# A fused Perceiver block: the second attention's values are turned on VectorE and TensorE instead of through memory, and the rounding of the down weights moves between engines

### What does this kernel compute?

```
x = x + xattn(layernorm(x), ctx, ctx, mask)   # 16 heads of 32; q/k/v/o 512 x 512 with bias
x = x + attn(layernorm(x))
      # q, k, v = (x @ w.T + b).reshape(b, 16, 64, 32): plain reshape, so a "head" is
      #   four rows of x, each cut in 16 tokens of 32; q and k turned by rot_cos[64], rot_sin[64]
      # p = softmax(q k^T / sqrt(32)); o = p v; transposed, reshaped, @ wo.T + bo
x = x + down(silu(gate(x)) * up(x))           # 512 -> 2048 -> 512
      # each of the three: rows rounded to 127 steps of their own maximum,
      # weights to round(w / mean|w|) clipped to -1..1
```

### What was edited?

- Values: VectorE turns the 128 x 512 values in 32 x 32 blocks (`vT`), 32 small products with pieces of the identity bring each block to its partitions in PSUM, and ScalarE and VectorE copy two of the four banks each into `v2`. The transfers to and from memory are gone; the load of the output weights moves ahead, as nothing stands before it.
- Order on TensorE: the scores come between the second and the third partial product of the values; the four small products for the row mean come after that third part; k's first partial product starts on the first half of the turned rows.
- Keys: the gain is multiplied into the key weights (GpSimd, before their split) and the key bias (VectorE, first thing in the tail) and no longer into the key rows.
- Down weights: ScalarE rounds all four quarters, 0 and 1 ahead of the square root, 2 behind it, 3 behind the four SiLUs. VectorE clips 0 to 2 in one run after its half of the `hqT` copy, GpSimd clips 3. VectorE has none of it between the attention's output and the residual add.
- The third block of the gated rows is rounded by ScalarE, which does 1, 2 and 3, not by GpSimd.

```diff
-ROUNDED_ON_ACT = {(0, 0), (0, 1), (0, 2), (0, 3), (1, 0), (2, 2), (2, 3)}
+ROUNDED_ON_ACT = {(0, 0), (0, 1), (0, 2), (0, 3), (1, 0), (2, 0), (2, 1), (2, 2), (2, 3)}
-ON_ACT, ON_POOL = (1, 3), (2,)
+ON_ACT = (1, 2, 3)
...
         def pe_tail(pe):
...
-            for k in range(KC):
-                mm = pe.matmul(y_mean_at, oT[:, k, :], wo_mean[:, 1, k:k + 1], start=(k == 0), stop=(k == KC - 1))
-            mm.then_inc(y_done, 1)
-            pe.wait_ge(hT_ready, 2)
-            pe_project_split(pe, 4, "k", qkv_done["k2p"])
+            pe_project_split(pe, 4, "k", qkv_done["k2p"], first=True)
             for bank, cols in zip(Q_BANKS, D_HALVES):
                 pe_project_split(pe, bank, "q", qkv_done["q2p"], cols)
-            pe_project_split(pe, 6, "v", qkv_done["v2p"])
-
+            pe_project_split(pe, 6, "v", qkv_done["v2p"], parts=range(2))
             pe.wait_ge(qk_turned, 3)
...
+            pe_project_split(pe, 6, "v", qkv_done["v2p"], parts=range(2, 3))
+            for k in range(KC):
+                mm = pe.matmul(y_mean_at, oT[:, k, :], wo_mean[:, 1, k:k + 1], start=(k == 0), stop=(k == KC - 1))
+            mm.then_inc(y_done, 1)
             for half in range(2):
-                pe_warm(pe, 4 if half else 5, 4)
-                if half:
-                    pe.wait_ge(v_biased, 1)
+                pe_warm(pe, 5 if half else 2, 5)
                 pe.wait_ge(exp2_done, half + 1)
...
+            pe.wait_ge(v_swapped, 1)
+            for i in range(B):
+                for qq in range(2):
+                    for par in range(2):
+                        at = RH * (B * (2 * qq + par) + i)
+                        for j in range(4):
+                            rows, to = slice(DK * j, DK * j + DK), DK * (2 * i + qq)
+                            mm = pe.matmul(PS[S * par:S * par + S, 4 + j, to:to + DK],
+                                           vT[rows, at:at + RH, :].rearrange("p r c -> p (r c)"), ident[rows, rows],
+                                           start=True, stop=True)
+            mm.then_inc(v_turned, 1)
+            pe.wait_ge(pT2_ready, 1)
             pe_weight_sum(pe, 2)
-            pe.wait_ge(v2_loaded, 16 * 2 * B)
+            for e in ("act", "dve"):
+                pe.wait_ge(v2_ready[e], 1)
...
+        def copy_values(name, eng):
+            eng.wait_ge(v_turned, 1)
+            eng.wait_ge(pv_done, 2 * G)
+            j = 2 * ("act", "dve").index(name)
+            for i in range(B):
+                ins = copy(name, eng, v2[:, i, 2 * j:2 * j + 4, 0:DK].rearrange("p (j q) d -> p j q d", q=2),
+                           PS[:, 4 + j:6 + j, 2 * DK * i:2 * DK * i + 2 * DK].rearrange("p j (q d) -> p j q d", d=DK))
+            ins.then_inc(v2_ready[name], 1)
...
         def act_tail(act):
...
+            copy_values("act", act)
             for half in range(2):
                 act.wait_ge(o2_turned, half + 1)
...
             act_table(act, 3, ACT.Sqrt)
+            act_round(act, 2, 0)
+            act_round(act, 2, 1)
+            act_sqrt(act, 2)
             act_round(act, 2, 2)
-            act_sqrt(act, 2)
...
             act_table(act, 4, ACT.Silu)
-            act_round(act, 2, 3)
...
+            act_round(act, 2, 3)
             act.wait_ge(gquant_step, 4)
             for m in ON_ACT:
...
         def dve_tail(dve):
+            def by_gain(row):
+                return row.rearrange("p (c d) -> p c d", d=DK), gain[:, :].unsqueeze(1).to_broadcast([P, NC, DK])
+            dve.wait_ge(k_gained, KC)
+            dve.wait_ge(bias_loaded["k"], 16)
+            tokens, factor = by_gain(bias["k"][:, :])
+            dve.tensor_tensor(tokens, tokens, factor, ALU.mult).then_inc(k_gained, 1)
             dve.wait_ge(x_centred, 3)
...
-            dve.tensor_tensor(tokens, tokens, gain[:, :].unsqueeze(1).to_broadcast([P, NC, DK]), ALU.mult).then_inc(k_gained, 1)
...
-            dve.wait_ge(bias_loaded["v"], 16)
-            dve.wait_ge(qkv_done["v2p"], 1)
-            norm_bias(v_row[:, :], 6, bias["v"][:, :]).then_inc(v_biased, 1)
...
+                if half == 0:
+                    dve.wait_ge(bias_loaded["v"], 16)
+                    dve.wait_ge(qkv_done["v2p"], 1)
+                    norm_bias(v_row[:, :], 6, bias["v"][:, :]).then_inc(row_biased, 1)
+            dve.wait_ge(y_done, 3)
+            dve.tensor_scalar(y_mean[:, :], y_mean_at, x_mean[:, 1:2], None, ALU.add).then_inc(mean_ready, 1)
+            dve.wait_ge(row_biased, 4)
+            dve.transpose(vT[:, :, :].rearrange("p r c -> p c r"),
+                          v_row[:, :].rearrange("p (c r) -> p c r", r=DK)).then_inc(v_swapped, 1)
             dve_total(dve, 2)
+            copy_values("dve", dve)
             dve_mean(dve, 2)
...
-            for q in range(2):
-                dve_ternary(dve, 2, q)
             dve.wait_ge(o_added, 1)
...
-            for q in range(2, QUARTERS):
+            for q in range(QUARTERS - 1):
                 dve_ternary(dve, 2, q)
...
-            sp.wait_ge(v_biased, 1)
-            sp.dma_start(v_scratch, v_row[:, :]).then_inc(v_stored, 16)
-            sp.wait_ge(v_stored, 16)
-            v_keys = v_scratch.rearrange("r d -> (r d)").rearrange("(q a i t d) -> a t i q d", a=2, i=B, t=S, d=DK)
-            for par in range(2):
-                for i in range(B):
-                    sp.dma_start(v2[S * par:S * par + S, i, :, 0:DK],
-                                 v_keys[par, :, i]).then_inc(v2_loaded, 16)
             load_projection("o", aw_o)
...
         @block.gpsimd
...
+            pool.wait_ge(aw_loaded["k"], 16)
+            for k in range(KC):
+                tokens = aw["k"][:, k, :].rearrange("p (c d) -> p c d", d=DK)
+                pool.tensor_tensor(tokens, tokens, gain[:, :].unsqueeze(1).to_broadcast([P, NC, DK]),
+                                   ALU.mult).then_inc(k_gained, 1)
...
-            for m in ON_POOL:
-                part = gated[:, m * BANK:(m + 1) * BANK]
-                pool.tensor_scalar(part, part, qs2[:, 0:1], MAGIC, ALU.mult, ALU.add).then_inc(g_rounded[m], 1)
+            e, count = rounded(2, QUARTERS - 1)
+            pool.wait_ge(w_rounded[e], count)
+            last = tern(2, QUARTERS - 1)
+            pool.wait_ge(tern_ready, 3 * QUARTERS - 1)
+            pool.tensor_scalar(last, last, -1.0, 1.0, ALU.max, ALU.min).then_inc(tern_ready, 1)
```

More of the change, by code:

```diff
@@ L93 @@
 HQ_BANKS = (5, 7)
-PV_BANKS, OT_BANKS = (1, 3), (5, 6)
+TURNED_BANKS, PV_BANKS, OT_BANKS = (0, 3), (1, 3), (5, 6)
 XO_BANKS, O_BANKS, Q_BANKS, DOWN_BANKS = (2, 7), (4, 7), (7, 5), (4, 6)
-ON_ACT, ON_POOL = (1, 3), (2,)
+ON_ACT = (1, 2, 3)
 WARM = 10
@@ L262, in build @@
         q_row, k_row = t.put("q_row", [P, D]), t.put("k_row", [P, D])
-        q2, k2 = t.put("q2", [P, DK, NC]), t.put("k2", [P, DK, NC])
+        q2, k2, vT = t.put("q2", [P, DK, NC]), t.put("k2", [P, DK, NC]), t.put("vT", [P, DK, NC])
         gated = Area(gated_at, t.at).put("gated", [P, FF])
@@ L272, in build @@
         gq, gqT = over_p2.put("gq", [P, FF], BF16), over_p2.put("gqT", [P, FF // P, R], BF16)
-        v_scratch = nc.dram_tensor("v_scratch", [R, D], F32).ap()
         wk_loaded = [sem(f"wk_loaded{i}") for i in range(len(WK_PIECES))]
@@ L310, in build @@
         bias_loaded = {n: sem("bias_loaded_" + n) for n in bias}
-        y_done, h_turned, hT_ready, hT_lo_ready = (sem(n) for n in ("y_done", "h_turned", "hT_ready", "hT_lo_ready"))
+        y_done, h_turned, hT_lo_ready = (sem(n) for n in ("y_done", "h_turned", "hT_lo_ready"))
+        hT_ready = {e: sem("hT_ready_" + e) for e in ("act", "dve")}
         wo_centred, x_centred, mean_ready = (sem(n) for n in ("wo_centred", "x_centred", "mean_ready"))
         qkv_done = {n: sem(n + "_done") for n in ("v2p", "q2p", "k2p")}
-        v_biased, v_stored, v2_loaded, v2_ones = (sem(n) for n in ("v_biased", "v_stored", "v2_loaded", "v2_ones"))
+        v_swapped, v_turned, v2_ones = (sem(n) for n in ("v_swapped", "v_turned", "v2_ones"))
+        v2_ready = {e: sem("v2_ready_" + e) for e in ("act", "dve")}
         row_biased, qk_turned = sem("row_biased"), sem("qk_turned")
@@ L326, in build @@
         h3_rounded = [sem(f"h3_rounded{h}") for h in range(2)]
-        g_rounded = [sem(f"g_rounded{m}") for m in range(FF // BANK)]
+        g_rounded = {e: sem("g_rounded_" + e) for e in ("act", "dve")}
         gqT_ready = {e: sem("gqT_ready_" + e) for e in ("act", "dve")}
         down_done, out_ready, stored = sem("down_done"), sem("out_ready"), sem("stored")
-        total_at = [PS[:, bank, 2 * HG * S:2 * HG * S + 1] for bank in (WB, WB)] + [PS[:, 7, 0:1]]
-        y_mean_at = PS[:, 2, 0:1]
+        total_at = [PS[:, bank, 2 * HG * S:2 * HG * S + 1] for bank in (WB, WB)] + [PS[:, 0, 0:1]]
+        y_mean_at = PS[:, 7, 0:1]
         def batch_cols(rows, b):
@@ L485, in pe_project, with pe_project_split @@
             mm.then_inc(done, 1)
-        def pe_project_split(pe, bank, name, done, cols=slice(0, D)):
```

(54 more changed lines are left out.)

### What does the profiler show before the change?

One profiled execution on the slowest core, in us unless ns is written; L12 is line 12 of the kernel. 1 busy time (PEld: TensorE's weight loads), 2 busy tenths in 40 slices (PEclk: granted clock), 3 DMA queues, 4 the chain that ended last, 5 costly groups with the idle time before them and its releaser, 6 DMA issues.

```text
span 279.6 us, 5721 instructions; the slowest of 8 cores (273.0 to 279.6 us)
## 1 busy us (share of the span) xinstructions
PE 260.2 (93%) x2415; PEld 197.6 (71%) x2415; DVE 164.1 (59%) x357; ACT 146.8 (53%) x185; POOL 51.7 (18%) x44
## 2 busy tenths in 40 slices
PE   5997899999999999999999989997999997697996
PEld 1875876798666888887778776786877885573344
DVE  1456565963448663424673556779824488099582
ACT  3456495894223583610679953595521567351741
POOL 1020010000000000000015202223460761591010
PEclk9599999999999999999999999999999999669799
DMA  5899996000104040306995021844927596510001
GB/s 127 225 266 269 300 360 213 1 1 13 64 2 150 2 150 3 97 2 195 311 352 175 25 75 77 301 151 155 328 72 279 166 300 252 148 43 0 2 0 38
DMA packets 14281, 39.77 MB, mean 142 GB/s; under 512 B 3760, under 2 KB 7600, under 8 KB 10800
## 3 DMA queue, kind: packets, MB, share of 16 engines
q1 hardware_dynamic: 14256, 39.41, 44.5%
HBM read 38.88 MB, written 0.52 MB: 141 GB/s over the span
## 4 chain that ended last, share of the span: by engine, by line
PE 65%; DVE 9%; ACT 8%; DMA 7%; SPq 6%; issue 4%; DVEq 0%
PE PS L346 14%; PE PS L347 12%; PE PS L351 12%; PE PS L413 6%; PE PS L398 5%; DMA wk_raw<-in_xw_k 5%; PE PS L437 4%; PE PS L586 3%; PE PS L494 3%; ACT prob L706 2%; SPq L1144 2%; SPq L1133 2%; DMA v<-v_scratch 1%; PE PS L456 1%; ACT probT L681 1%
## 5 line engine op out<-in xcount | busy, mean ns | idle before, releaser
L346 PE MATMUL PS<-c_hi,wk_hi 128*128 128x512 f32 (+2 forms) x128 | 46.8, 372 | 4.3 <-ACT c_hi L692 2.5
L347 PE MATMUL PS<-c_hi,wk_lo 128*128 128x512 f32 (+2 forms) x128 | 44.4, 353 | 0.0
L346 PE MATMUL PS<-wv_hi,c_hi 128*128 128x512 f32 (+1 forms) x104 | 43.0, 413 | 0.0
L347 PE MATMUL PS<-wv_hi,c_lo 128*128 128x512 f32 (+1 forms) x104 | 41.2, 396 | 0.0
L351 PE MATMUL PS<-c_lo,wk_hi 128*128 128x512 f32 (+2 forms) x128 | 34.6, 352 | 0.0
L346 PEld LDWEIGHTS PS<-c_hi,wk_hi 128*128 128x128 f32 x128 | 25.1, 196 | 12.9 <-issue 4.6
L836 DVE CUSTOM_DVE_ANT_0 prob<-PS,nmask,nmax 128x402 f32<-128x402 f32 x48 | 27.7, 632 | 10.4 <-PE PS L398 10.2
L351 PE MATMUL PS<-wv_lo,c_hi 128*128 128x512 f32 (+1 forms) x104 | 32.6, 395 | 0.0
L634 ACT ACTIVATE v_sb<-PS 128x512 f32<-128x512 f32 (+1 forms) x20 | 11.9, 597 | 36.9 <-PE PS L351 36.8
L413 PE MATMUL PS<-ident,prob 128*128 128x128 f32 (+1 forms) x208 | 25.4, 273 | 2.9 <-DVE probT L686 1.6
L706 ACT ACTIVATE prob<-prob,nmax 128x1608 f32<-128x1608 f32 x16 | 26.2, 1636 | 3.4 <-DVE nmax L836 3.4
(11 more groups left out here) (197 smaller groups left out, 395.5 us busy)
## 6 DMA issues: line engine op xcount, KB each, us to landing
c_raw<-in_ctx SPq DMA_DIRECT2D x8, 512.0 KB, 6.0
gate_in<-in_w_gate SPq DMA_DIRECT2D x4, 1024.0 KB, 19.7
up_in<-in_w_up SPq DMA_DIRECT2D x4, 1024.0 KB, 9.2
down_in<-in_w_down SPq DMA_DIRECT2D x4, 1024.0 KB, 12.3
up_in<-in_w_gate SPq DMA_DIRECT2D x3, 1024.0 KB, 7.2
raw_first<-in_w_up SPq DMA_DIRECT2D x2, 1024.0 KB, 5.5
raw_keys<-in_w_up SPq DMA_DIRECT2D x2, 1024.0 KB, 7.8
c_raw<-in_ctx SPq DMA_DIRECT2D x4, 322.0 KB, 6.0
```

The source lines that it names most:

```text
L346: pe.matmul(psum, lh, rh, start=(half == 0 and i == 0), stop=False)
L347: pe.matmul(psum, ll, rh, start=False, stop=False)
```

### How fast was the old version?

| | before |
|---|---|
| time, median of 3 runs | 284.04 us (281.97 to 284.6) |
| profiled execution: time | 281.36 us |
| its span, slowest core (5) | 279.6 us |
| spans of cores 0 to 7 | 276.2, 273.3, 276.4, 274.5, 274.3, 279.6, 273.0, 277.4 us |
| granted TensorE clock, mean, cores 0 to 7 | 0.981, 0.981, 0.981, 0.974, 0.975, 0.963, 0.987, 0.969 |
| busy on core 5: PE, DVE, ACT, POOL | 93%, 59%, 53%, 18% |
| DMA | 39.77 MB, mean 142 GB/s |

### Faster or slower?

Slower: a run takes 1.7% more time than it did.

The changed kernel is slower: 287.79 us (median of 4 runs, 287.64 to 288.3) against 283.45 us before; the ratio is 1.017, with a 95% interval of 1.014 to 1.021. A second set of runs on another chip gave 286.76 against 281.36 us, 1.019 (1.011 to 1.027).

The account below looks back on a forecast made before the run. The prediction took the tail as a serial chain with no engine the limit and the slowest core setting the time. Its terms summed to about 3 us on either kind of core, giving 281.0 us, range 279.2 to 283.4.

Parts of the forecast that it names:

- a clip on GpSimd beside VectorE's last roundings: End of the tail: named as a cost, together with a third gated block for ScalarE to round, 0.3 us.
- The values on chip, 2.5 us on ordinary cores: Attention, core 0: 3.1 us of DMA wait before the value products goes; products and copies cost about 0.6, leaving 2.5.
- Nothing from the values on a late core: Attention, core 5: late down sums delay the exponentials; the new pieces fill the 1.0 us wait, give or take 0.4.
- VectorE's roundings off the path, 1.9 us on a late core, under 1 us elsewhere: Behind attention: without two roundings VectorE adds the projection's second half sooner, 1.9 us on core 5, under 1 on core 0.
- The root was forecast 2.7 us sooner: Square root on core 0, at 252.86 us before: about 2.7 us sooner, though ScalarE's two roundings (1.9 us each) precede it.
- The clock in the feed-forward, up to 1 us: Core 5: a shorter wait between warming products and feed-forward may keep TensorE's clock up, worth up to 1 us.
- The way to the other side that was named: Tail: key bias scaling waits for a late load, ScalarE's roundings delay the square root; ends at 285 us. Slower: 0.07.

### Why was the prediction wrong?

The forecast was 281.0 us, 2 to 3 us faster. The kernel took 287.8 us, outside the range, and became slower.

**The main cause.** The change gives the clip of the last quarter of the down weights to GpSimd, behind ScalarE's last rounding, and so beside VectorE's rounding of the gated rows. There it takes 7.08 us, and VectorE's 128 x 512 rounding, 0.49 us alone, is held for 6.9 us, on the chain that ends last. With that one clip moved to VectorE, where it takes 0.68 us, the kernel took 278.5 us, and the kernel before 282.5 beside it. With a clip of the same size added on GpSimd that nothing waits for, it took 285.5, and the rounding was held for 6.88 us again. The hold is thus between the two engines and not in the data. The Trainium skill, "SBUF — State Buffer", section "Who interferes with whom", states that VectorE and GpSimd share a port pair as an exclusive lock, that a VectorE `tensor_scalar` in a two-port mode takes it, and that the loser blocks for the whole instruction. By that rule the trace agrees: 6.88 us held for a GpSimd instruction of 7.08 us, 1.69 for one of 1.90.

**The step that failed** is the term "a clip on GpSimd beside VectorE's last roundings", which with a third gated block on ScalarE was put at 0.3 us. With a clip added on GpSimd for which nothing waits, the kernel was 7.0 us slower; the third gated block costs next to nothing (with the clip on VectorE the last stage took 9.74 us on core 0, 9.64 before). Two things were wrong in the term. It has no length for the clip, and no row of the kernel before has a clip on GpSimd: its scaling of the same number of elements takes 1.98 us on core 0, but max and min cost 7.08 where multiply and add cost 1.90. And it was priced as a small slow-down of VectorE, when the profile of the kernel before already showed a hold. In its timeline of core 5, VectorE's clip of a down quarter takes 2.35 and 2.27 us while GpSimd scales the quarters:

```profile
244.51 8.31 POOL L1124 TENSOR_SCALAR down_in<-down_in,wscale 128x2048 f32<-128x2048 f32 x3
...
247.59 2.35 DVE L981 TENSOR_SCALAR tern_down<-tern_down 128x2048 bf16<-128x2048 bf16 x1
...
251.10 2.27 DVE L981 TENSOR_SCALAR tern_down<-tern_down 128x2048 bf16<-128x2048 bf16 x1
```

The same operation on core 0 before, where GpSimd was done with its last quarter at 239.62 + 8.79 = 248.41 us:

```profile
239.62 8.79 POOL L1124 TENSOR_SCALAR down_in<-down_in,wscale 128x2048 f32<-128x2048 f32 x4 [1.57 <-DVE wscale L961]
246.61 2.35 DVE L981 TENSOR_SCALAR tern_down<-tern_down 128x2048 bf16<-128x2048 bf16 x1
250.12 0.69 DVE L981 TENSOR_SCALAR tern_down<-tern_down 128x2048 bf16<-128x2048 bf16 x1
```

**The values on chip, 2.5 us on ordinary cores.** The step: the value products, which waited 3.1 us behind their last other input for the reload through memory, wait for small products and copies instead. The size was about right: with the trip through memory put back into the changed kernel (with the clip on VectorE) it was 2.7 us slower. It was read from core 0 alone, though: the wait from the turned weights to the value products fell there from 3.1 to 0.8 us, and over the eight cores its median fell from 2.6 to 0.8. The way there was partly another. On core 0 the exponentials are 2.1 us nearer to the value products, and the products and projection behind them are 2.4 us shorter, because TensorE's granted clock stayed at 1.00 from 240 to 260 us where it had been 0.83.

**Nothing from the values on a late core.** The step: where the down weights land late, the exponentials are late too, and the new pieces fill the time that the reload took. The new pieces took 1.1 us behind the turned weights, as the old wait had (1.0), and that was forecast. But the turned weights themselves came 1.0 us later behind the exponentials (5.41 us, 4.39 before), so the value products stood 6.51 us behind the exponentials instead of 5.37. The granted clock was 0.50 from 240 to 246 us in both kernels, after TensorE had waited for the exponentials (2.0 us, 2.7 before). At this level the first four turns of the weights took 1.12 us instead of 0.66, and a fifth warming product (0.43 us) stands ahead of the other four turns.

**VectorE's roundings off the path, 1.9 us on a late core, under 1 us elsewhere.** This held on the late core: from the end of the output projection to the transposes of the quantised rows it took 4.72 us instead of 6.59. On core 0 it became 0.3 us longer (5.21 for 4.92), and the reason is the same hold as in the main cause, in small: VectorE's 128 x 512 `h` comes due while GpSimd still scales the last down quarter (until 243.75 + 7.83 = 251.58 us), and takes 0.96 us instead of 0.48. Core 0 after, then before:

```profile
243.75 7.83 POOL L1159 TENSOR_SCALAR down_in<-down_in,wscale 128x2048 f32<-128x2048 f32 x4 [1.84 <-DVE wscale L989]
...
250.91 0.96 DVE L1096 TENSOR_SCALAR h<-x_res,mv 128x512 f32<-128x512 f32 x1
```

```profile
252.74 0.48 DVE L1061 TENSOR_SCALAR h<-x_res,mv 128x512 f32<-128x512 f32 x1
```

So it is on seven of the eight cores; only on core 6, where `h` starts 0.7 us behind GpSimd's end, it takes 0.48. ScalarE's two roundings did hold the square root back, by 0.4 us on core 0, but off the chain: it was done at 251.58 us, and VectorE, busy with `h` and the maximum, used it at 252.50. The root was forecast 2.7 us sooner; counted from the first residual add of the tail it came 4.7 us sooner (26.74 us for 31.47), as the stages ahead of it gained more than the 2.5 us.

**The clock in the feed-forward, up to 1 us.** It was worth more: on a late core the 32 gate and up products took 7.08 us instead of 8.76, as the granted clock from 260 to 264 us was 1.00 instead of 0.59. Before, TensorE had stood still for 1.8 us between the last warming product and the transposes; now the warming products reach up to them. On core 0 the stage gained 0.9 us from ScalarE having no rounding ahead of the SiLUs.

**The way to the other side that was named** (key bias ahead of the residual add, and the held square root, 285 us) was not it. On the slowest core the load of the bias made VectorE wait 1.3 us, and its first half add came about 0.3 us late (2.38 us behind the start of the projection, 2.08 before; 0.7 late on cores 3 and 4), but on all eight cores the second half came on time, 3.7 us behind that start as before. The square root stayed off the chain, as said above.

Taken together, the terms other than the clip were forecast at about 3.3 us and measured at 4.0 us (282.5 to 278.5); the clip's 7 us outweighed them. That these agree is partly luck. The late core's values cost 1.1 us that the sum has not, and the clock gave more than it has. The sum also puts the start of the tail at no change, and in every profile of a kernel with the change it came 1.2 to 2.8 us later than in the one profile before; what of it belongs to the change is open.

### What carries over to other kernels?

Before work is given to GpSimd, look at what VectorE does in the same stretch, and price it as a hold until GpSimd's instruction ends, not as a share: a GpSimd instruction of 7 us beside the chain costs nearly 7 us if a VectorE rounding of SBUF rows like the one here comes due at its start. Take a duration from a row with the same operation, and look in the profile for one VectorE operation that has two durations; what GpSimd did in the longer ones is the answer. A clip that costs VectorE 0.7 us behind its urgent work is not worth moving.

### What did the runs show of the hardware?

- GpSimd, 128 x 2048 in bf16 with two constants: 7.08 us for max and min on all eight cores, 1.90 us for multiply and add (one execution).
- The hold is selective. With GpSimd's clip running, VectorE's 128 x 1 `tensor_scalar` still took 0.15 to 0.20 us; the 128 x 512 f32 one from and to SBUF waited. The Trainium skill, "SBUF — State Buffer", section "Who interferes with whom", ties the hold of a VectorE instruction with one SBUF input to the two-port modes. Which mode an instruction ran in, no trace here shows. Size alone does not spare an instruction: on the slowest core after, VectorE's 128 x 1 `root` product of two inputs took 1.39 us and ended at 230.59 us, 0.02 us behind GpSimd's split of the query weights, where most of its like took 0.22.

```profile
229.20 1.39 DVE L963 SCALAR_TENSOR_TENSOR root<-root,root,root 128x1 f32<-128x1 f32 x1
```

- A stall on another engine is paid for again on TensorE. After 7 us with TensorE busy for 1.14, the granted clock was 0.71 over the following 8 us, and the 32 down products took 4.67 us in the chain where they take 3.51 at the higher level (2.4 GHz). From the first `gq` to the last add the eight cores took 6.4 to 7.2 us, 5.9 with the clip on VectorE.
- Left open: in single profiles the kernels with the change began the tail later than the kernel before, at 219.5 to 220.3 us in five of them and 221.1 in the first, against 218.3 (medians of eight cores). In the second profile of the change the untouched first stage (to ScalarE's split of the value weights) was that much later already (37.7 against 35.9 us, means); in the kernel with the clip on VectorE it accounts for 0.7 of it (36.6). The new work on the key weights was not tried alone.
